# Four graph attention layers: dummy matmuls at the start, a last turn with other operations, and new instruction orders

## The edit

At the start VectorE fills a piece of the unused tile `y` with ones, and TensorE runs 18 matmuls on it, in place of 12 transposes of the identity; four more such matmuls stand between the transposes of the first two graphs and the first projection. In turn 15 the exponentials of the second attention come without accumulated row sums, and VectorE takes these in three reductions. Also in turn 15, with e the clamped ELU plus one, h the layer's input and g the gate, `(e - h - 1) * g + x` becomes `e * g + (x - (1 + h) * g)`: VectorE forms `(1 + h) * g` in `hM`, GpSimd subtracts it from x. All orders of all engines and the table of PSUM banks are new, with the same work otherwise.

Some operations change engine. Of the 48 evictions of queries and keys ScalarE did 41 and VectorE 7; now 27 and 21. ScalarE has 9 roundings of weights instead of 13, GpSimd 19 instead of 15. VectorE had 3 of the 16 roundings of gT, ScalarE 13; now ScalarE has 16. GpSimd has 30 of the 32 products with the score vectors instead of 27, all 16 first roundings of the scores instead of 12, 9 row normalizations instead of 10, and 13 additions of bias to x instead of 14. ScalarE has 38 of 48 copies of the transposed weights of layers 1 and 3 instead of 36.

```diff
@@ PE: functions, and the start of its order
-            pe.wait_ge(ident_in, 16)
-            warm(0)            # 12 transposes of the identity
+            def warm(n):
+                for _ in range(18):
+                    last = pe.matmul(bank("warm", 0)[:, 0:N], y[:, 0:N], y[:, 0:N], start=True, stop=True)
+                last.then_inc(s["warm"], 1)
+            def warm_again(n):
+                for _ in range(4):
+                    last = pe.matmul(bank("warm1", 0)[:, 0:N], y[:, 0:N], y[:, 0:N], start=True, stop=True)
+                last.then_inc(s["warm1"], 1)
+            pe.wait_ge(s["dummy"], 1)
+            warm(0)
+            pe.wait_ge(s["warm"], 1)
+            pe.wait_ge(ident_in, 16)
             pe.wait_ge(s["m_h_DVE"], 1)
             m_hT(0)
-            pe.wait_ge(s["m_h_POOL"], 1)
+            pe.wait_ge(s["m_h_DVE"], 2)
             m_hT(1)
+            pe.wait_ge(s["m_hT"], 2)
+            warm_again(0)
+            pe.wait_ge(s["warm1"], 1)
             pe.wait_ge(s["m_lo"], 2)
-            qk(3, 0)
+            qk(5, 0)
...
@@ SP: loads
             load_x(0)
-            load_ident()
             load_x(1)
-            load_weights("q2", 0)
-            load_weights("q3", 0)
             load_weights("q5", 0)
-            load_weights("q0", 0)
-            load_weights("v1", 0)
-            load_weights("q4", 0)
-            load_adj(0)
+            load_ident()
             load_weights("q1", 0)
+            load_weights("q0", 0)
+            load_weights("q2", 0)
+            load_x(2)
+            load_cols()
+            load_weights("q4", 0)
+            load_weights("q3", 0)
+            load_weights("v0", 0)
+            load_weights("v1", 0)
+            load_adj(0)
...
@@ ScalarE: turn 15
-            z_exp(0, 15)       # and quads 1, 2
+            def z_exp_alone(q, n):
+                for a in range(4 * q, 4 * q + 4):
+                    head = LG[:, a * N:(a + 1) * N]
+                    last = act.activation(head, head, ACT.Exp, scale=-1.0, bias=neg_max[:, 1, a:a + 1])
+                last.then_inc(s["zq_exp"], 1)
...
@@ VectorE: functions, and the end of its order
+            def fill_dummy():
+                dve.memset(y[:, 0:N], 1.0).then_inc(s["dummy"], 1)
+            def z_row_sums(q, n):
+                dve.tensor_reduce(den[:, 4 * q:4 * q + 4], quad(LG, q).rearrange("p (a n) -> p a n", a=4), AX.X, ALU.add).then_inc(s["zq_sum"], 1)
+            def t_gate(n):
+                dve.scalar_tensor_tensor(hM[:, 0, :], hG[:, n % HELD, :], 1.0, gate[:, n % GATES, :], ALU.add, ALU.mult).then_inc(s["t_gate"], 1)
+            def mixed_last(n):
+                dve.tensor_tensor(ey[:], ey[:], gate[:, n % GATES, :], ALU.mult).then_inc(s["mixed_last"], 1)
...
             pv_norm(15)
+            dve.wait_ge(s["g_sigmoid_POOL"], 15)
+            t_gate(15)
             dve.wait_ge(s["y_exp"], 16)
             elu_plus(15)
             dve.wait_ge(s["w"], 16)
-            less_h(15)
-            dve.wait_ge(s["d_DVE"], 3)
-            mixed(15)
-            dve.wait_ge(s["mixed"], 16)
+            mixed_last(15)
+            dve.wait_ge(s["x_less"], 1)
+            dve.wait_ge(s["mixed_last"], 1)
             mix_in(15)
@@ GpSimd
+            def x_less(n):
+                pool.tensor_tensor(x1[:, n % B, :], x1[:, n % B, :], hM[:, 0, :], ALU.subtract).then_inc(s["x_less"], 1)
...
+            pool.wait_ge(s["t_gate"], 1)
+            x_less(15)
```

More of the change, by code:

```diff
@@ L474, in _ @@
-            m_rstd(4)
+            pool.wait_ge(w_in["g1"], 16)
+            round_weights("g1", 0)
+            pool.wait_ge(s["hi_POOL"], 7)
+            rest_weights("h0", 0)
+            pool.wait_ge(s["m_var_POOL"], 3)
+            m_rstd(4)
+            pool.wait_ge(s["hi_POOL"], 8)
+            rest_weights("g1", 0)
+            pool.wait_ge(s["m_mv"], 6)
+            m_var(5)
+            pool.wait_ge(s["m_rstd"], 5)
+            m_shift(4)
+            pool.wait_ge(s["m_var_POOL"], 4)
@@ L514, in _ @@
+            pool.wait_ge(w_in["q5"], 32)
+            round_weights("q5", 1)
+            pool.wait_ge(s["m_var_DVE"], 3)
+            m_rstd(6)
+            xb(2)
+            pool.wait_ge(s["m_var_DVE"], 4)
+            m_rstd(7)
+            pool.wait_ge(s["hi_POOL"], 10)
+            rest_weights("q5", 1)
+            xb(3)
+            pool.wait_ge(s["m_rstd"], 7)
+            m_shift(6)
+            xb(4)
+            rest_weights("q3", 1)
             pool.wait_ge(vec_in[0][2], 16)
@@ L624, in _ @@
             round_weights("o0", 1)
+            pool.wait_ge(w_in["v1"], 32)
+            round_weights("v1", 1)
+            pool.wait_ge(s["m_shift_POOL"], 5)
+            m_h(8)
+            pool.wait_ge(s["mixed"], 2)
+            mix_in(1)
+            pool.wait_ge(s["hi_POOL"], 13)
+            rest_weights("v1", 1)
+            pool.wait_ge(vec_in[1][0], 16)
+            pool.wait_ge(s["m_h_POOL"], 5)
+            xb(8)
+            rest_weights("o0", 1)
+            pool.wait_ge(s["p_rden"], 7)
@@ new lines, in _ @@
+            p_norm(6)
+            pool.wait_ge(s["g_th"], 5)
+            g_prod(1, 4)
+            g_prod(0, 4)
+            pool.wait_ge(s["g_var_DVE"], 2)
+            g_rstd(5)
+            xf(4)
+            pool.wait_ge(s["g_rstd"], 6)
+            g_shift(5)
+            pool.wait_ge(s["g_sd"], 5)
+            g_hi3(4)
+            m_rstd(9)
+            pool.wait_ge(s["g_hi3"], 5)
+            g_rest1(4)
+            pool.wait_ge(s["m_rstd"], 10)
+            m_shift(9)
+            pool.wait_ge(s["g_rest1_POOL"], 3)
@@ new lines, in _ @@
+            g_var(6)
+            g_prod(1, 5)
+            pool.wait_ge(s["g_var_POOL"], 5)
+            g_rstd(6)
+            rest_weights("o1", 1)
+            pool.wait_ge(s["g_sd"], 6)
+            g_hi3(5)
+            pool.wait_ge(s["g_hi3"], 6)
+            g_rest1(5)
+            pool.wait_ge(s["g_rest1_POOL"], 4)
+            g_mid3(5)
+            g_sigmoid(4)
+            pool.wait_ge(s["g_mid3_POOL"], 5)
+            g_rest2(5)
+            pool.wait_ge(s["g_rest2"], 6)
+            g_sd3(5)
@@ L713, in _ @@
+            round_weights("h0", 1)
             pool.wait_ge(s["z_masked"], 18)
             mask_edges(7)
-            pool.wait_ge(s["m_h_POOL"], 7)
-            xb(11)
+            pool.wait_ge(s["hi_POOL"], 16)
+            rest_weights("h0", 1)
+            pool.wait_ge(s["g_th"], 7)
+            g_prod(1, 6)
+            g_prod(0, 6)
+            pool.wait_ge(s["g_mv"], 8)
+            g_var(7)
+            pool.wait_ge(s["g_var_POOL"], 6)
+            g_rstd(7)
+            pool.wait_ge(s["g_rstd"], 8)
@@ L768, in _ @@
             g_sd3(7)
+            pool.wait_ge(s["w"], 6)
+            less_h(5)
+            pool.wait_ge(s["g_mv"], 9)
+            g_var(8)
+            pool.wait_ge(s["g_var_POOL"], 7)
+            g_rstd(8)
+            pool.wait_ge(s["g_rstd"], 9)
+            g_shift(8)
+            xf(7)
             pool.wait_ge(s["mixed"], 6)
@@ new lines, in _ @@
+            z_small(2, 4)
+            act.wait_ge(s["qk"], 26)
+            qe(5, 4)
+            qe(2, 4)
+            act.wait_ge(s["z_max"], 13)
+            z_exp(0, 4)
+            act.wait_ge(s["z_masked"], 15)
+            z_small(1, 4)
+            act.wait_ge(s["z_max"], 14)
+            z_exp(2, 4)
+            act.wait_ge(s["pt_ps"], 8)
+            pt_copy(7)
+            act.wait_ge(s["z_max"], 15)
+            z_exp(1, 4)
+            act.wait_ge(s["g_shift_DVE"], 2)
+            g_h(6)
@@ L1702, in _ @@
-            z_exp(1, 14)
+            gc_copy(13)
+            act.wait_ge(s["z_masked"], 45)
+            z_small(0, 14)
+            z_exp(1, 14)
+            g_gate(15)
+            act.wait_ge(s["z_max"], 44)
+            z_exp(0, 14)
             act.wait_ge(s["sdT_ps"], 16)
             g_sdT(15)
+            act.wait_ge(s["z_max"], 45)
+            z_exp(2, 14)
+            act.wait_ge(s["gpt_ps"], 44)
+            gpt_copy(0, 14)
+            act.wait_ge(s["x2_POOL"], 13)
             act.wait_ge(s["pv_norm"], 14)
@@ L1838, in g_rest1, with g_mid3 @@
                 dve.tensor_tensor(rest1, whole, part[0], ALU.subtract).then_inc(s["g_rest1_DVE"], 1)
+            def g_mid3(n):
+                part, whole, rest1, rest2 = score_parts(n)
+                dve.tensor_copy(part[1], rest1).then_inc(s["g_mid3_DVE"], 1)
             def g_gadd(n):
@@ L1939, in _ @@
+            dve.wait_ge(s["hi_ACT"], 3)
+            rest_weights("q3", 0)
             dve.wait_ge(s["m_stats"], 3)
             m_mv(2)
-            dve.wait_ge(s["m_mv"], 3)
-            m_var(2)
+            setup_idb(0)
+            dve.wait_ge(s["qk"], 1)
+            qe(5, 0)
+            dve.wait_ge(s["m_rstd"], 3)
+            m_shift(2)
+            dve.wait_ge(s["qk"], 5)
+            qe(3, 0)
+            qe(0, 0)
+            dve.wait_ge(s["setup_idb"], 1)
+            setup_sel(0)
@@ L1952, in _ @@
+            s_max(0)
```

(283 more changed lines are left out.)

3088 lines of the change are left out of this document (1369 added, 1719 removed), and 43 rows, old and new, of the table BANKS.

## The computation

```python
def attention(h, Wq, bq, Wk, bk, Wv, bv, Wf, bf, mask):        # layers 0, 2
    q, k, v = heads(h @ Wq + bq), heads(h @ Wk + bk), heads(h @ Wv + bv)
    scores = einsum('bhqd,bhkd->bhqk', q, k) / sqrt(64)
    probs = softmax(scores + where(mask, 0, -9e15))
    return merge(einsum('bhqk,bhkd->bhqd', probs, v)) @ Wf + bf

def graph_attention(f, adj, W, b, w_src, w_dst, H_w, H_b):     # layers 1, 3
    h = einsum('bnd,ade->bane', f, W); th = tanh(h)
    attn = th @ w_src + swap(th @ w_dst)
    attn = where(attn >= 0, attn, 0.2 * attn)
    attn = softmax(where(~adj, -999.0, attn))
    out = elu(merge(einsum('banm,bame->bane', attn, h) + b))
    gate = sigmoid(f @ H_w.T + H_b)
    return gate * out + (1 - gate) * f

for layer in (0, 1, 2, 3):
    h = relu(layernorm(x))
    x = x + (attention if layer % 2 == 0 else graph_attention)(h, ...)
```

## Baseline

| | before |
|---|---|
| time, median of 3 runs | 306.53 us (306.38 to 306.77) |
| the profiled execution's own time | 307.19 us |
| its span, slowest core | 305.4 us (cores: 301.9 to 305.4) |
| TensorE matmul busy | 273.7 us (90%), 2492 instructions |
| VectorE busy | 270.7 us (89%), 1011 instructions |
| ScalarE busy | 244.8 us (80%), 858 instructions |
| GpSimd busy | 221.3 us (72%), 397 instructions |
| chain that ended last | PE 32%, POOL 28%, DVE 26%, ACT 8%, issue 3%, DMA 2% |

### Profiler output for the unedited kernel

One profiled execution on the slowest core, in us unless ns is written; L12 is line 12 of the kernel. 1 busy time (PEld: TensorE's weight loads), 2 busy tenths in 40 slices (PEclk: granted clock), 3 DMA queues, 4 the chain that ended last, 5 costly groups with the idle time before them and its releaser, 6 DMA issues.

```text
span 305.4 us, 7407 instructions; the slowest of 8 cores (301.9 to 305.4 us)
## 1 busy us (share of the span) xinstructions
PE 273.7 (90%) x2492; PEld 240.2 (79%) x2492; DVE 270.7 (89%) x1011; ACT 244.8 (80%) x858; POOL 221.3 (72%) x397
## 2 busy tenths in 40 slices
PE   3799999999999999999899999999999999975461
PEld 3699889798888898989798898979898878763350
DVE  2746999899989998999899999999899988999973
ACT  1436765699969999799789997889799989997861
POOL 2995999761989989986988788966684549775320
PEclk9999999999999999999999999999999999999755
DMA  6993787200000002000000000000000000000001
GB/s 149 244 210 95 196 232 211 64 3 0 3 0 2 1 2 80 1 3 0 2 0 3 3 0 2 0 3 2 2 26 2 28 2 2 26 27 3 26 26 52
DMA packets 16741, 13.25 MB, mean 43 GB/s; under 512 B 2240, under 2 KB 16704, under 8 KB 16704
## 3 DMA queue, kind: packets, MB, share of 16 engines
q1 hardware_dynamic: 16704, 12.79, 15.8%
HBM read 11.21 MB, written 1.57 MB: 42 GB/s over the span
## 4 chain that ended last, share of the span: by engine, by line
PE 32%; POOL 28%; DVE 26%; ACT 8%; issue 3%; DMA 2%; SPq 0%; POOLq 0%; DVEq 0%; ACTq 0%
PE psum L2827 11%; PE psum L2848 8%; POOL LA L413 5%; DVE LG L1854 5%; PE psum L2902 5%; POOL prod L375 4%; DVE psum L1848 4%; DVE LA L1777 3%; POOL w_lo L345 3%; POOL x L368 3%; DVE sd L1829 2%; PE psum L2820 2%; PE psum L2898 2%; ACT LA L1051 2%; PE psum L2908 2%
## 5 line engine op out<-in xcount | busy, mean ns | idle before, releaser
L1082 ACT ACTIVATE LG<-LG,neg_max 128x128 f32<-128x128 f32 x192 | 74.4, 397 | 2.4 <-DVE neg_max L1854 2.2
L1854 DVE CUSTOM_DVE_ANT_0 LG<-psum,LG 128x128 f32<-128x128 f32 x192 | 43.6, 284 | 0.3
L1051 ACT ACTIVATE LA<-LA,neg_max 128x128 f32<-128x128 f32 x96 | 37.2, 395 | 2.2 <-DVE neg_max L1777 1.9
L1082 ACT ACTIVATION_READ_ACCUMULATOR LG<-LG,neg_max 128x1 f32 x192 | 37.6, 196 | 0.0
L1848 DVE COPY_PREDICATED_SCALAR psum<-no_edge,no_edge_score 128x512 f32 x48 | 34.1, 745 | 1.8 <-PE psum L2898 1.5
L2902 PE MATMUL psum<-idf,LG 128*128 128x128 f32 x192 | 30.5, 293 | 4.5 <-ACT LG L1082 3.6
L413 POOL TENSOR_SCALAR LA<-LA,rden 128x128 f32<-128x128 f32 x60 | 23.0, 404 | 12.4 <-DVE rden L1785 12.3
L375 POOL TENSOR_TENSOR prod<-th,vec 128x384 f32<-128x384 f32 x27 | 27.7, 1041 | 5.9 <-ACT th L1068 5.8
L2902 PEld LDWEIGHTS psum<-idf,LG 128*128 128x128 f32 x192 | 23.4, 150 | 8.3 <-ACT LG L1082 4.6
L2848 PE MATMUL psum<-hT_hi,w_hi 128*128 128x256 f32 x144 | 27.2, 299 | 1.2 <-DVE hT_lo L1767 1.2
L1074 ACT ACTIVATE LG<-psum 128x512 f32<-128x512 f32 x43 | 25.0, 595 | 3.5 <-DVE psum L1848 3.3
(11 more groups left out here) (138 smaller groups left out, 844.3 us busy)
## 6 DMA issues: line engine op xcount, KB each, us to landing
stage<-w_hg SPq DMA_DIRECT2D x8, 288.0 KB, 6.2
vec<-vecs SPq DMA_DIRECT2D x12, 192.0 KB, 7.4
stage<-w_vf SPq DMA_DIRECT2D x6, 288.0 KB, 5.1
x<-x SPq DMA_DIRECT2D x8, 192.0 KB, 5.5
out<-x SPq DMA_DIRECT2D x8, 192.0 KB, 1.9
stage<-w_qk SPq DMA_DIRECT2D x6, 192.0 KB, 5.9
LG<-w_qk SPq DMA_DIRECT2D x4, 192.0 KB, 5.2
PTG<-w_qk SPq DMA_DIRECT2D x2, 192.0 KB, 5.9
```

What stands on the lines that cost most here:

```text
L1051: last = act.activation(head, head, ACT.Exp, scale=-1.0, bias=neg_max[:, 0, h:h + 1], accum_out=rsum[:, h:h + 1])
L1082: last = act.activation(head, head, ACT.Exp, scale=-1.0, bias=neg_max[:, 1, a:a + 1], accum_out=den[:, a:a + 1])
L1854: last = dve.tensor_tensor_reduce(head, bank(f"z{q}", n)[:, a % 4 * N:(a % 4 + 1) * N], head, -1.0, HUGE, ALU.add, ALU.min, neg_max[:, 1, ...
```

## Timing with the edit

Faster: a run takes 3.2% less time than it did.

| | before | after |
|---|---|---|
| time, median | 306.65 us (306.38 to 307.44) | 296.76 us (296.14 to 297.67) |
| ratio | | 0.9676, interval 0.9645 to 0.9707 |
| span, by core | 301.9 to 305.4 us | 293.3 to 295.9 us |

A forecast was written before the change was run, and what follows sets the result against it. The prediction took the long middle as bound by TensorE and VectorE throughput; 2.8 us at the start and 1.1 us in the last turn sum to 3.9 us, 302.6 us, and 0.6 us more gives 302.0 us, range 298.5 to 305.5.

The forecast's parts named there:

- the middle: From 60 to 100 us, limited by throughput with TensorE and VectorE nearly full: a new order can win little, counted zero.
- The start: First projections: dummy matmuls that need no input bring TensorE's full rate from the first projection on, 2.8 us.
- a like loss: At the start, rounding of weights on GpSimd may hold back about the 0.5 us by which the first projection starts sooner.
- the subtraction that leaves the chain: Last turn, between the ELU and the gate: 0.56 us leave the chain, being done beside the exponential.
- accumulator reads: Last turn: 0.09 us behind each of twelve exponentials, 1.1 us in all, about half of them on the path.
- The stretch before the end: Before the end: a better filled stretch, allowed 0.6 us more gain.
- The other side: Sixteen turns: TensorE waits on VectorE or GpSimd 0.4 us each, 6.4 us, giving about 309 us; chance of slower 0.14.

## Afterwards

### Why the prediction was wrong

**The main cause, shown by leaving it out.** The new joint order of all engines, with its PSUM banks, makes 8.7 of the 9.9 us (give or take 1.1). A kernel with the old orders and both hand-made parts (dummy matmuls and new last turn) took 305.49 us, 1.2 us under before; the changed kernel, which differs from it by orders, banks and the engines of some operations, took 296.76. The lead over that kernel with old orders, taken at the moments when TensorE had done the same share of its matrix columns (mean of eight cores), is nil at a tenth (37.0 against 36.9 us), 6.9 us at 94% (262.6 against 255.7), and 8.2 us at the end of the span. The new orders without either hand-made part were not run: the dummies were worth 2.1 us and the last turn 1.4 us when taken out of the changed kernel one at a time, so if these add up, the orders by themselves bring 6.4 us, still the largest part.

**Where it failed: the middle was written off as full.** The prediction read TensorE at 39.13 of 40 us and VectorE at 38.72, concluded that a new order can win little, and counted zero. The same share of the matrix work takes 225.6 us there in the old orders and 218.8 in the new. Windows of core 4 over this stretch, from 10% to 94% of the columns, first the old orders with both parts, then the changed kernel (stretch, length, busy time of PE, PEld, DVE, ACT, POOL, then PEclk, DMA share, GB/s):

```profile
37.00:262.60 225.60, 219.46 (x2070) 193.26 (x2068) 213.45 (x815) 197.13 (x705) 176.13 (x329) 1.00 0.08 22
```

```profile
36.90:255.70 218.80, 215.92 (x2077) 194.20 (x2075) 209.63 (x812) 195.03 (x699) 182.00 (x335) 1.00 0.11 25
```

TensorE's idle time falls from 225.60 - 219.46 = 6.1 us to 218.80 - 215.92 = 2.9 us. That is 3.3 of 6.8 us. The other 3.5 us were booked as busy, though the work is the same: matmul ends are modelled, so a call that starts late hides its lateness behind the end of the one before. The starts of the matmuls show it. Taking for each pair of neighbouring kinds of call the shortest usual distance as its price, the rest is waiting: an estimate of 9.8 us with the old orders and 4.7 with the new (mean of eight cores; how kinds are grouped moves it by a microsecond or so). Changes from one kind of call to another went from 226 to 211, which saves 1.2 us by the same prices. Together that is 6.3 of the 6.8 us. A TensorE that was 97% busy over this stretch (219.46 of 225.60 us) thus had 6.1 us of visible and some 3.7 us of hidden waiting, twice the whole forecast of 4.5 us.

**What in the order does it is only half settled.** It is not the new share of evictions of queries and keys alone: moved to the new engines in the old orders they made the kernel 4.4 us slower than before. It is not mainly that VectorE is full: with three quarters of the masking left out, 17 us less for it, the old orders gained 2.7 us, and their distance to the new ones stayed at 7.4 (6.5 to 8.4). It is not a few badly placed calls on TensorE: five swaps aimed at 3.46 us of waits gave nothing that can be measured, since the dependent call further on then waited. In the traces TensorE's visible idle time over the stretch shrank behind every engine, in the mean of eight cores from 3.1 to 1.5 us behind VectorE, 1.9 to 1.2 behind GpSimd and 0.7 to 0.2 behind ScalarE. What is left is that the orders of all engines fit each other. That is argued and not shown: no experiment here took the new order apart by engine or by stretch, and the share of the PSUM banks, of the loads' new order and of the work moved to GpSimd was not tried.

**The start, mechanism right, size too large.** The prediction took 2.8 us for dummy matmuls that keep TensorE at the full rate. The rate did nearly double from the first projection on (three matmuls in 0.35 us instead of 0.64). The dummies alone on the old orders brought 1.4 us, and leaving them out of the changed kernel cost 2.1. The term was read from core 4, where three matmuls take 0.64 us until 17.6 us; on core 7 they do so until 13.3 us, and with the dummies the mean of the cores gains 2.3 us at the start. The old middle then used up 0.8 of it. The prediction also had the first projection start 0.5 us sooner and set a like loss against it; in the changed kernel it started 1.0 us sooner, at 10.0 instead of 10.9 us in the mean of the cores. The Trainium skill, page "TensorE: Matmul & The Clock Gate", section "What's actually happening", says that the array runs at 1.2 GHz until it has been busy a while, and that the moment of the rise is not tied to the kernel's start; the trace agrees with both: starts of 0.64 and 0.34 us apart, and a rise at 17.6 us on one core and 13.3 on another. The same section of the Trainium skill gives ±500 ns for how far that moment varies; between the cores of this execution it varied by 4 us, and the measurement decides.

**The last turn, two terms, one right.** The prediction took 0.56 us for the subtraction that leaves the chain, and 0.5 us for accumulator reads. The rearranged gate saved nothing: from the start of the last `y` to the end of the last addition, before took 3.64 us and the changed kernel 3.86, in the mean of the cores. The clamp of the ELU on VectorE took 1.21 or 1.22 us instead of 0.56, on all eight cores, beside GpSimd's subtraction of x, which had begun 0.2 us before it; in the changed kernel with the old last turn, which has no such subtraction, it took 0.56 us again on all eight. Here is the pair in the old orders with the new turn, core 4, VectorE and GpSimd:

```profile
297.50 1.21 DVE L1884 SCALAR_TENSOR_TENSOR ey<-ey,y 128x384 f32<-128x384 f32 x1 [0.27 <-ACT ey L1103]
298.75 0.56 DVE L1926 TENSOR_TENSOR ey<-ey,gate 128x384 f32<-128x384 f32 x1
```

```profile
297.31 0.99 POOL L426 TENSOR_TENSOR x<-x,hM 128x384 f32<-128x384 f32 x1 [1.33 <-DVE hM L1923]
```

VectorE's operation ends 0.41 us after GpSimd's, as if it had begun only near the end of it. The Trainium skill, page "SBUF — State Buffer", section "Terms", calls the ports that the two engines share locked for a whole instruction, so that the loser is blocked; by that rule the operation would take about its own 0.56 us after GpSimd's end, and the trace, with 0.41 us, fits that nearly. The exponentials without their reads did help in the new orders. Putting the whole last turn back cost the changed kernel some 1.4 us, though this is at the edge of the intervals and holds one wait more. Compared on cores with the same granted clock at the end, the stretch from the last maximum to the last `y` was 0.4 to 0.6 us shorter with the new turn, about what the prediction took for the reads. On the old orders the turn as a whole brought nothing: from the last maximum to the end 11.47 us instead of 11.34 at a granted clock near 0.5, and 10.62 instead of 10.34 at 0.61.

**The stretch before the end, about right.** The prediction allowed 0.6 us for a better filled stretch there. From 94% of the columns to the end the changed kernel is 1.3 us quicker than the old orders with both parts (8.2 - 6.9), but part of that is the granted clock, which differs from core to core; on cores of the same clock the stretch from the last maximum to the end takes 11.03 against 11.47 us at 0.50 and 10.04 against 10.62 at 0.61, so 0.4 to 0.6 us.

**The other side.** The rival was that the new order costs TensorE 0.4 us in each turn, 6.4 us in all. It won 6.8 us in the middle. The two were equally open from the rows shown, and the range, 298.5 to 305.5 us, held neither. That "faster" came true is in good part luck: what the forecast rested on, the dummies and the last turn, brought 1.2 us in the old orders and some 3.5 us at most in the new, and the rest came from the term counted as zero.

### What to carry to other kernels

A busy share of 98% is no bound by itself when matmul ends are modelled: add up the starts against the shortest distances seen, and take the hidden waits as open to a new order. In a kernel like this one, whose engines all run fixed orders near their limit, repairing one wait moved it to the next dependent call, and relieving one engine gave little; price the joint order as a term of its own, with a wide range on both sides. Before work is put on GpSimd beside a chain on VectorE, count the chain's next operation that reads two tensors as waiting for it. Read a warm-up gain from the mean of the cores, not from one, and compare the ends of two kernels on cores with the same granted clock.

### What was not expected of the hardware

A VectorE operation with two inputs from SBUF that takes 0.56 us alone took 1.21 to 1.22 us in sixteen of sixteen cases (eight cores, two kernels) when a GpSimd operation of 0.99 us had begun 0.2 us earlier. Behind the three small matmuls of the graph attention's scores, which start within 0.01 us of each other, the next call starts 0.31 us later at the soonest, on all eight cores and in both orders; behind the last of the 12 and 24 matmuls of 128 columns it is 0.20 us, where most of these start 0.01 us apart. The rate of TensorE rose 4 us earlier on one core than on another in the same execution. A core whose granted clock was 0.61 over its last 15.4 us needed 1.0 us less from the last maximum to the end than one near 0.50: 10.34 against 11.34 us before the change, 10.04 against 11.03 after it.
